# Moving two GpSimd steps of a graph-attention kernel to VectorE: the low part of one x chunk, and the flags of the non-zero rows

## The chip, the cores and the metric

One Trainium2 chip, one of its cores. The metric is device time in microseconds of one execution. The engines are named as in the profile: PE (TensorE matmuls), PEld (its weight loads), DVE (VectorE), ACT (ScalarE), POOL (GpSimd) and SP (SyncE, here only a queue that issues DMAs).

## What is computed

Sixteen batches of 512 rows with 512 features go through one graph-attention layer. Only the first 20 rows of a batch are keys and values. Cut to what matters:

```python
row_zero = v.sum(-1) == 0
q_exp = where(row_zero[..., None], 0.0, q[:, None, :])
self_feat = concat([v, q_exp], -1) @ W_self.T + b_self
output = self_feat
for d in range(2):
    A = adj_f if d == 0 else swapaxes(adj_f, 1, 2)
    A = A[:, :, :20, :]
    cond, vb = A.sum(-1), A @ w_bias + b_bias
    qh = (self_feat @ Wq[d].T + bq[d]).reshape(B, N, 16, 32)
    kh = (kv @ Wk[d].T + bk[d]).reshape(B, 20, 16, 32)      # kv = self_feat[:, :20]
    aff = einsum('bnhd,bmhd->bnhm', qh, kh) / sqrt(32)
    aff = where(cond[:, :, None, :] > 0, aff, NEG) + vb[:, :, None, :]
    w = softmax(aff)
    output += heads(w @ kv, Wout[d]) + bout[d]
return v + relu(output)
```

## The kernel before

Features lie on the 128 partitions in FC = 4 chunks, rows on the free axis. A product in full float32 precision is made of three products of float32r halves: every operand is split into a high part (a copy by ACT) and a low part (a subtraction). For x these are `xh` (ACT, L722) and `xl = x - xh` (helper `x_low`, POOL L1252; in batch 0 two of its four chunks are made on DVE, L1168).

The loop runs over the 16 batches, as a software pipeline: batch b does the softmax and the attention of batch b, and the features (`self_feat`, n = b + 1), the labels and the first score tile of the next one. The order on each engine is written by hand in one function `batch` per engine, and semaphores join them. The steps that matter here, per batch:

- PE: `scores` (L581) for the row tiles t = 1, 2, 3 of batch b, then `self_feat(n, f)` for f = 0 to 3 (L512 to L514), transposes of the weights (L595), `scores(n, t=0)`, then the attention products (L641, L651). Batches 1, 4, 7, 10 and 13 also hold `key_products` (L548), in eight units between the chunks of `self_feat`; I call them group batches. A unit writes a PSUM bank pair that ACT copies to `gh` (`evict_g`, L759) and DVE turns into `gl` (`g_low`, L986), and a later unit waits for `s_gl`.
- DVE: `shift(t)` adds the scores to z (L1030) and takes the maximum (L1032); `total(t)` sums the exponentials (L1045, L1047); `add_query` (L973), `label_sum`, `g_low`, `sf_low` (L979, L981), `label_mask` (L1024, which needs the mask load of two batches ahead), then `shift(n, 0)`.
- POOL: `sub_max` (L1271), `normalise_rest` (L1275) and `normalise` (L1283) for each tile, `x_low` of the next batch between them, then `value_rest`, `add_x` (a DMA issued from POOL that adds x into the result, L1299), `sf_low` (L1256), `bias` (L1259) four times, with `nonzero(b + 2)` (L1289) after the first.
- ACT: the exponentials (L880), the labels (L742), `row_sums` (L728), the evictions of PSUM.
- SP, in this order: the constants `load_c`, then `load_x(b + 2)`, which waits for the low parts of x (`x_lows`), `load_rows` (waits for `s_rsum`), `load_mask(b + 2)` (waits for `s_prod`, the labels), `store_out(b - 1)` (waits for `add_x` to land), `store_nonzero(b + 2)` (waits for `nonzero`), `load_rows(b + 3, 0)`, `load_nonzero(b + 2)` (waits until the store has landed), then `load_v(b + 1)`, 16 small DMAs.

Of the kernel before, what the change touches and what calls it, by code (L numbers as in the profile page):

```python
# [9 lines left out]
ALU = mybir.AluOpType  # L10
# [5 lines left out]
FC = F // P  # L16
# [28 lines left out]
def build(nc, B, a, out):  # L45
# [4 lines left out]
    with ExitStack() as ctx:  # L50
# [26 lines left out]
        rsum, nzc = sb("rsum", [P, T]), sb("nzc", [P, T])  # L77
# [15 lines left out]
        def slots(*held):  # L93
            made = {}
            for k in range(max(len(h) for h in held)):
                with ExitStack() as own:
                    for n, h in enumerate(held):
# [74 lines left out]
        s_xn0, s_xnin, s_rsum, s_nzc, s_nzst, s_nzin = (sem("rows0_in"), sem("rows_in"), sem("row_sums"), sem("nonzero_rows"), sem("nonzero_stored"),  # L172
                                                 sem("nonzero_in"))
        s_xh, s_xl, s_xl1 = sem("x_high_done"), sem("x_low_done"), sem("x_low_done1")
# [31 lines left out]
        XP = 2  # L206
# [37 lines left out]
        def x_lows(n, c):  # L244

            if n == 0:
                return s_xl, c + 1
            if n == 1:
                return (s_xl, FC + c + 1) if c < XP else (s_xl1, c + 1 - XP)
            return s_xl, FC + XP + (n - 2) * FC + c + 1  # L250

        def wt_bank(b, c):

# [702 lines left out]
        def _(dve):  # L956
# [19 lines left out]
            def sf_low(n, slot):  # L976
                f = FC - 1
                dve.wait_ge(s_sfh, n * FC + FC)
                nc.vector.tensor_tensor(gen[:, f % 2, :], gen[:, f % 2, :], sfh[:, f, :].bitcast(F32), ALU.subtract).then_inc(s_sfd, 1)  # L979
                dve.wait_ge(s_sfd, n + 1)  # L980
                nc.vector.scalar_tensor_tensor(sfl[:, f, :], nz[:], qb[:, f, bass.ds(n, 1)], gen[:, f % 2, :], ALU.mult, ALU.add).then_inc(s_sfl, 1)  # L981
# [40 lines left out]
            def label_mask(n):  # L1022
                dve.wait_ge(s_mskin, n * 16 + 16)
                nc.vector.tensor_reduce(cond[:].rearrange("p t (d m) -> p t d m", d=D), msk[:], AX_X, ALU.add).then_inc(s_cond, 1)  # L1024

            def shift(b, slot, t):
                dve.wait_ge(s_aff, b * T + (t + 1))
                dve.wait_ge(s_bx, b * T + (t + 1))
                zt = z[slot][:, t, :].rearrange("p (s e) -> p s e", s=2)
                nc.vector.tensor_tensor(zt, aff[:, t % 2, :, 0:SH], zt, ALU.add).then_inc(s_z, 1)  # L1030
                dve.wait_ge(s_z, b * T + (t + 1))
                nc.vector.tensor_reduce(mx[:, t, :], z[slot][:, t, :].rearrange("p (g m) -> p g m", m=M), AX_X, ALU.max).then_inc(s_mx, 1)  # L1032
# [137 lines left out]
            def first_batch(b, slot):  # L1170
                n, other = b + 1, 1 - slot
                shift(b, slot, 0)
                x_low(n, XP)
                shift(b, slot, 1)
                x_low(n, XP + 1)
                total(b, slot, 0)
                shift(b, slot, 2)
                total(b, slot, 1)
                shift(b, slot, 3)
                add_query(n, other, 0)  # L1180
                total(b, slot, 2)
                total(b, slot, 3)
                dve.wait_ge(s_bx, T)
                label_sum(n, 0)
                label_sum(n, 1)
                add_query(n, other, 1)
                add_query(n, other, 2)
                label_mask(n + 1)
                add_query(n, other, FC - 1)
                sf_low(n, other)  # L1190
                shift(n, other, 0)
                for j in range(HG):
                    add_sf(b, slot, j)

            def batch(b, slot, i, ahead):
                if b == 0:
                    return first_batch(b, slot)
                n, other = b + 1, 1 - slot
                next_g, pair = next_group(b) is not None, next_group(b)
                total(b, slot, 0)  # L1200
                shift(b, slot, 1)
                shift(b, slot, 2)
                total(b, slot, 1)
                if ahead == 0:
                    last_shift(b, slot, 0)
                    last_shift(b, slot, 1)
                    last_sub_max(b, slot, 3)
                    total(b, slot, 2)
                    total(b, slot, 3)
                    last_normalise(b, slot, 3)  # L1210
                    for c in LAST_ORDER[1::2]:
                        last_evict_wt(c)
                    last_out(b, slot, 1)
                    last_out(b, slot, 2)
                    last_out(b, slot, 3)
                    return
                shift(b, slot, 3)
                total(b, slot, 2)
                add_query(n, other, 0)
                total(b, slot, 3)  # L1220
                if next_g:
                    g_low(pair, 0)
                    g_low(pair, 1)
                add_query(n, other, 1)
                if next_g:
                    g_low(pair, 2)
                    g_low(pair, 3)
                add_query(n, other, 2)
                dve.wait_ge(s_bx, b * T + T)
                label_sum(n, 0)  # L1230
                label_sum(n, 1)
                if next_g:
                    g_low(pair, 4)
                    g_low(pair, 5)
                    g_low(pair, 6)
                add_query(n, other, FC - 1)
                if next_g:
                    g_low(pair, 7)
                sf_low(n, other)
                if ahead == 2:  # L1240
                    label_mask(b + 2)
                shift(n, other, 0)
                for j in range(HG):
                    add_sf(b, slot, j)
# [4 lines left out]
        def _(pool):  # L1249
            def x_low(n, c):  # L1250
                pool.wait_ge(s_xh, n * FC + (c + 1))
                nc.gpsimd.tensor_tensor(xl[:, c, :], x[:, c, :], xh[:, c, :].bitcast(F32), ALU.subtract).then_inc(s_xl, 1)  # L1252
# [27 lines left out]
            def normalise(b, slot, t):  # L1280
# [1 line left out]
                pool.wait_ge(s_wr, b * T + (t + 1))  # L1282
                nc.gpsimd.tensor_tensor(z[slot][:, t, 0:HG * P].rearrange("p (g m) -> p g m", m=MA), zt(slot, t)[:, :, 0:MA],  # L1283
                                        heads(rcp, t, MA), ALU.mult).then_inc(s_w, 1)

            def nonzero(n):
                pool.wait_ge(s_rsum, n * 2 + 2)
                pool.wait_ge(s_nzst, n * 16)
                nc.gpsimd.tensor_scalar(nzc[:], rsum[:], 0.0, 0.5, ALU.is_equal, ALU.is_lt).then_inc(s_nzc, 1)  # L1289

            def value_rest(b):
                pool.wait_ge(s_vin, b * (16 * VD) + 16 * VD)
# [23 lines left out]
            def batch(b, slot, i, ahead):  # L1316
                n, other = b + 1, 1 - slot
                if b == 0:
                    sub_max(0, 0, 0)
                    bias(0, 0, 3)  # L1320
                    x_low(1, 0)
                    sub_max(0, 0, 1)
                    normalise_rest(0, 0, 0)
                    x_low(1, 1)
                    normalise(b, slot, 0)
                else:
                    if ahead >= 1:
                        x_low(n, 0)
                        x_low(n, 1)
                    pool.wait_ge(s_pv, b * HG)  # L1330
                    normalise_rest(b, slot, 0)
                    normalise(b, slot, 0)
                    sub_max(b, slot, 1)
                    if ahead >= 1:
                        x_low(n, 2)
                sub_max(b, slot, 2)
                if b > 0 and ahead >= 1:
                    x_low(n, FC - 1)
                normalise_rest(b, slot, 1)
                normalise(b, slot, 1)  # L1340
                if ahead >= 1:
                    sub_max(b, slot, 3)
                normalise_rest(b, slot, 2)
                normalise(b, slot, 2)
                normalise_rest(b, slot, 3)
                if ahead >= 1:
                    normalise(b, slot, 3)
                value_rest(b)
                if b > 0:
                    add_x(b - 1)  # L1350
                if ahead >= 1:
                    for f in range(FC - FL):
                        sf_low(n, other, f)
                    pool.wait_ge(s_vred, n * D + D)
                    pool.wait_ge(s_cin, n * 16 + 16)
                    for t in range(T):
                        bias(n, other, t)
                        if t == 0 and ahead == 2:
                            nonzero(b + 2)
                    sub_max(n, other, 0)  # L1360
                else:
                    pool.wait_ge(s_relu, b * HG + 1)
                    nc.gpsimd.tensor_tensor(sff[b % 3][:, 0, :], sff[b % 3][:, 0, :], x[:, 0, :], ALU.add).then_inc(s_y, 1)
# [58 lines left out]
```

## Time and profile before

| | us |
|---|---|
| median of 3 runs | 607.12 |
| the three runs | 607.15, 607.12, 604.36 |
| the profiled execution, its own time | 607.15 |
| its span, first to last instruction | 605.2 |
| PE busy in the span | 586.9 |
| POOL busy | 449.4 |
| DVE busy | 440.2 |
| ACT busy | 412.6 |

The span is 1.95 us shorter than the time of the same execution; what lies around it is not in the trace. A timeline row gives the start, the duration and, in brackets, how long the engine had been idle before it and which instruction released it. A busy time of an engine is a share over stages with different limits, so the waits and the timeline of a stage are to be read beside it.

### The profile page before, as it was taken

Reading aid. Unit: us, or ns where it says so; the run is one execution under the profiler, and the core shown is the slowest. Engines: PE = TensorE matmul, PEld = TensorE weight load, DVE = VectorE, ACT = ScalarE, POOL = GpSimd, SP = SyncE. Lnnn points to the kernel's source line nnn. Section 1 sums busy time; section 2 is a strip of 40 time slices with the busy share of each in tenths; the row PEclk is TensorE's granted clock in tenths of the full one; section 3 lists DMA queues with packets and bytes.
Section 4 is the critical chain, followed back from the end, with each engine's and each line's share of the span. In section 5 each row is a group of like instructions: output and inputs, shape, how many; then the busy total and the mean of one; then the engine's idle time right before and its main releaser. Section 6 shows DMA issues by size and latency. Waiting matters only on the chain.

```text
span 605.2 us, 11305 instructions
## 1 busy us (share of the span) xinstructions
PE 586.9 (97%) x4303; PEld 497.6 (82%) x4303; DVE 440.2 (73%) x640; ACT 412.6 (68%) x829; POOL 449.4 (74%) x414
## 2 busy tenths in 40 slices
PE   9999999999999999999999999999999999999991
PEld 6987897988888888889887798988888888889870
DVE  4895787778676778767487867677786867776681
ACT  5658645886777797767658685869777676767340
POOL 0301299966898985899977689898769999768860
PEclk9999999999999999999999999999999999999997
DMA  8985425275666758274847647484828584750507
GB/s 314 429 298 146 114 80 180 84 191 127 211 186 198 186 150 225 61 224 129 252 134 211 167 153 224 115 257 131 232 64 254 137 247 137 229 152 27 142 4 209
DMA packets 42868, 106.06 MB, mean 175 GB/s; under 512 B 12478, under 2 KB 26302, under 8 KB 36414
## 3 DMA queue, kind: packets, MB, share of 16 engines
q1 hardware_dynamic: 40654, 89.61, 45.7%
q0 software_dynamic: 2160, 15.73, 13.5%
q8 instruction: 34, 0.56, 0.4%
q14 instruction: 20, 0.16, 0.1%
HBM read 85.84 MB, written 19.47 MB: 174 GB/s over the span
## 4 chain that ended last, share of the span: by engine, by line
PE 66%; DVE 8%; POOL 7%; DMA 6%; ACT 6%; SPq 3%; issue 2%; DVEq 0%; ACTq 0%
PE aff L581 28%; PE gen L512 6%; PE gen L513 6%; PE gen L514 6%; PE aff L548 4%; PE tp L595 3%; POOL z L1271 3%; DMA msk<-in_mask 2%; PE gen L641 2%; PE gen L651 2%; DVE gl L986 2%; ACT gh L759 2%; DMA sff<-in_x 2%; POOL xl L1252 2%; POOL z L1283 1%
## 5 line engine op out<-in xcount | busy, mean ns | idle before, releaser
L581 PE MATMUL aff<-gh,sfh 128*128 128x320 f32 x504 | 117.9, 315 | 1.1 <-DVE z L1030 0.9
L581 PE MATMUL aff<-gh,sfl 128*128 128x320 f32 x504 | 114.8, 309 | 0.0
L581 PE MATMUL aff<-gl,sfh 128*128 128x320 f32 x504 | 114.7, 309 | 0.0
L1271 POOL TENSOR_TENSOR z<-z,mx 128x640 f32<-128x640 f32 x63 | 82.5, 1310 | 43.0 <-DVE mx L1032 43.0
L880 ACT ACTIVATE z<-z 128x640 f32<-128x640 f32 x63 | 46.6, 740 | 95.1 <-POOL z L1271 94.9
L1259 POOL TENSOR_TENSOR z<-cb,bx 128x640 f32<-128x640 f32 x64 | 102.1, 1697 | 11.1 <-PE tp L514 10.2
L512 PE MATMUL gen<-xh,w1h 128*128 128x512 f32 x256 | 104.4, 408 | 0.6 <-POOL xl L1252 0.5
L513 PE MATMUL gen<-xl,w1h 128*128 128x512 f32 x256 | 101.2, 395 | 0.0
L514 PE MATMUL gen<-xh,w1l 128*128 128x512 f32 x256 | 101.2, 395 | 0.0
L1252 POOL TENSOR_TENSOR xl<-x,xh 128x512 fp32r<-128x512 f32 x62 | 83.2, 1376 | 24.2 <-ACT xh L722 24.2
L1256 POOL TENSOR_TENSOR sfl<-sff,sfh 128x512 fp32r<-128x512 f32 x48 | 64.6, 1479 | 42.5 <-ACT sfh L747 42.5
L581 PEld LDWEIGHTS aff<-gh,sfh 128*128 128x128 f32 x504 | 83.1, 188 | 14.5 <-issue 13.2
L742 ACT ACTIVATE prod<-msk,wb 128x160 f32<-128x160 int32 x176 | 90.1, 587 | 0.0
L1030 DVE TENSOR_TENSOR z<-aff,z 128x640 f32<-128x640 f32 x63 | 51.6, 819 | 44.9 <-PE aff L581 44.9
L581 PEld LDWEIGHTS aff<-gl,sfh 128*128 128x128 f32 x504 | 84.3, 188 | 0.0
L581 PEld LDWEIGHTS aff<-gh,sfl 128*128 128x128 f32 x504 | 84.2, 188 | 0.0
L973 DVE SCALAR_TENSOR_TENSOR sff<-nz,qb,gen 128x512 f32<-128x512 f32 x64 | 46.8, 733 | 35.7 <-PE gen L514 33.5
L1283 POOL TENSOR_TENSOR z<-z,rcp 128x512 f32<-128x512 f32 x63 | 66.9, 1062 | 4.9
L986 DVE TENSOR_TENSOR gl<-aff,gh 128x480 fp32r<-128x480 f32 (+1 forms) x96 | 51.3, 590 | 21.9 <-ACT gh L759 21.9
L747 ACT ACTIVATE sfh<-sff 128x512 fp32r<-128x512 f32 x64 | 40.3, 631 | 38.3 <-DVE sff L973 37.2
L1045 DVE TENSOR_REDUCE rcp<-z 128x32 f32<-128x640 f32 x64 | 51.9, 810 | 15.6 <-ACT z L880 15.6
L512 PEld LDWEIGHTS gen<-xh,w1h 128*128 128x128 f32 x256 | 48.1, 188 | 12.5 <-POOL xl L1252 0.9
(160 smaller groups left out, 1109.5 us busy)
## 6 DMA issues: line engine op xcount, KB each, us to landing
x<-in_x SPq DMA_DIRECT2D x16, 1024.0 KB, 6.8
xn<-in_xn SPq DMA_DIRECT2D x31, 512.0 KB, 6.7
sff<-in_x POOLq DMA_DIRECT2D x15, 1024.0 KB, 9.7
out_y<-sff SPq DMA_DIRECT2D x15, 1024.0 KB, 5.1
msk<-in_mask SPq DMA_DIRECT2D x16, 880.0 KB, 8.5
cb<-c_scratch SPq DMA_DIRECT2D x16, 320.0 KB, 4.3
nz<-nz_scratch SPq DMA_DIRECT2D x16, 256.0 KB, 3.5
wkT<-in_wkT SPq DMA_DIRECT2D x4, 512.0 KB, 7.4
```

The source lines that it names most:

```text
L512: nc.tensor.matmul(acc, lh, rh, start=first, stop=False)
L513: nc.tensor.matmul(acc, lh, rl, start=False, stop=False)
L514: return nc.tensor.matmul(acc, ll, rh, start=False, stop=last)
L581: mm = nc.tensor.matmul(aff[:, t % 2, half, 0:SH], s, g[:, b - starts[group(b)], f, half * SH:(half + 1) * SH], start=(f == 0 and i == 0), ...
L742: last = nc.scalar.activation(prod[:, :, :, l], msk[:, :, :, :, l].rearrange("p t d m -> p t (d m)"), ACT.Copy, scale=wb[:, l:l + 1])
L986: lo = nc.vector.tensor_tensor(g_part(gl, pair, u, r), g_bank(pair, u, r), g_part(gh, pair, u, r).bitcast(F32), ALU.subtract)
L1045: nc.vector.tensor_reduce(rcp[:, t, :], z[slot][:, t, :].rearrange("p (g m) -> p g m", m=M), AX_X, ALU.add).then_inc(s_sum, 1)
L1252: nc.gpsimd.tensor_tensor(xl[:, c, :], x[:, c, :], xh[:, c, :].bitcast(F32), ALU.subtract).then_inc(s_xl, 1)
L1256: nc.gpsimd.tensor_tensor(sfl[:, f, :], sff[n % 3][:, f, :], sfh[:, f, :].bitcast(F32), ALU.subtract).then_inc(s_sfl2, 1)
L1259: nc.gpsimd.tensor_tensor(z[slot][:, t, :].rearrange("p (q e) -> p q e", q=QG), cb[:].rearrange("p (q e) -> p q e", q=QG), bx[:, t].rearra ...
L1271: nc.gpsimd.tensor_tensor(zt(slot, t), zt(slot, t), heads(mx, t, M), ALU.subtract).then_inc(s_sub, 1)
L1283: nc.gpsimd.tensor_tensor(z[slot][:, t, 0:HG * P].rearrange("p (g m) -> p g m", m=MA), zt(slot, t)[:, :, 0:MA], heads(rcp, t, MA), ALU.mul ...
```

## The change

Two steps leave POOL for DVE.

1. `x_low(n, 3)`, the fourth chunk of the low part of the next x, in the batches 1 to 14. On POOL it stood between `sub_max(b, 2)` and `normalise_rest(b, 1)`. On DVE it stands between `shift(b, 1)` and `shift(b, 2)`. It counts `s_xl1` instead of `s_xl`, and `x_lows`, which tells PE and SP what to wait for, is changed to match.
2. `nonzero(b + 2)`, the flags of the rows whose sum is not zero, in the batches 0 to 13. On POOL it stood after the first of four `bias` steps. On DVE it stands after `sf_low(n)` and ahead of `label_mask(b + 2)` (in batch 0 `label_mask` comes earlier and `shift(n, 0)` follows). DVE's own form of the step compares with `not_equal`; the helper was there already for batches 0 and 1.

```diff
@@ x_lows
-            return s_xl, FC + XP + (n - 2) * FC + c + 1
+            return (s_xl, FC + XP + (n - 2) * (FC - 1) + c + 1) if c < FC - 1 else (s_xl1, XP + n - 1)
@@ DVE, first_batch
                 sf_low(n, other)
+                nonzero(n + 1, True)
                 shift(n, other, 0)
@@ DVE, batch
                 shift(b, slot, 1)
+                if ahead >= 1:
+                    x_low(n, FC - 1)
                 shift(b, slot, 2)
...
                 sf_low(n, other)
                 if ahead == 2:
+                    nonzero(b + 2, True)
                     label_mask(b + 2)
@@ POOL
-            def nonzero(n):
-                pool.wait_ge(s_rsum, n * 2 + 2)
-                pool.wait_ge(s_nzst, n * 16)
-                nc.gpsimd.tensor_scalar(nzc[:], rsum[:], 0.0, 0.5, ALU.is_equal, ALU.is_lt).then_inc(s_nzc, 1)
@@ POOL, batch
                 sub_max(b, slot, 2)
-                if b > 0 and ahead >= 1:
-                    x_low(n, FC - 1)
                 normalise_rest(b, slot, 1)
...
                         bias(n, other, t)
-                        if t == 0 and ahead == 2:
-                            nonzero(b + 2)
```

On POOL, in batch 1 and alike in every batch up to 14, these steps stood in a row around the third `sub_max`:

```order
L1271 TENSOR_TENSOR z<-z,mx 128x640 [waits max_done]
L1252 TENSOR_TENSOR xl<-x,xh 128x512 [waits x_high_done]
L1271 TENSOR_TENSOR z<-z,mx 128x640 [waits max_done]
L1252 TENSOR_TENSOR xl<-x,xh 128x512 [waits x_high_done]
L1275 TENSOR_TENSOR zr<-z,rcp 128x128 [waits recip_done]
L1283 TENSOR_TENSOR z<-z,rcp 128x512 [waits rest_weights_done]
L1271 TENSOR_TENSOR z<-z,mx 128x640 [waits max_done]
```

Now (the same functions have other line numbers on POOL):

```order
L1275 TENSOR_TENSOR z<-z,mx 128x640 [waits max_done]
L1256 TENSOR_TENSOR xl<-x,xh 128x512 [waits x_high_done]
L1275 TENSOR_TENSOR z<-z,mx 128x640 [waits max_done]
L1279 TENSOR_TENSOR zr<-z,rcp 128x128 [waits recip_done]
L1287 TENSOR_TENSOR z<-z,rcp 128x512 [waits rest_weights_done]
L1275 TENSOR_TENSOR z<-z,mx 128x640 [waits max_done]
```

The second of the two `xl` rows is gone, so the fourth `sub_max` follows the third more closely. On DVE the row appears between two shifts of the same batch; this is the changed kernel:

```order
L1030 TENSOR_TENSOR z<-aff,z 128x640 [waits bias_done,scores_ready]
L1032 TENSOR_REDUCE mx<-z 128x32 [waits z_done]
L1168 TENSOR_TENSOR xl<-x,xh 128x512 [waits x_high_done]
L1030 TENSOR_TENSOR z<-aff,z 128x640 [waits bias_done,scores_ready]
L1032 TENSOR_REDUCE mx<-z 128x32 [waits z_done]
L1045 TENSOR_REDUCE rcp<-z 128x32 [waits exp_done]
```

What moved is the one L1168 row; all around it is as before. At the end of a batch, again on DVE in the changed kernel, the flags stand between the low part of the features and the mask sum:

```order
L979 TENSOR_TENSOR gen<-gen,sfh 128x512 [waits sf_high_done]
L981 SCALAR_TENSOR_TENSOR sfl<-nz,qb,gen 128x512 [waits sf_low_part]
L965 TENSOR_SCALAR nzc<-rsum 128x4 [waits nonzero_stored,row_sums]
L1024 TENSOR_REDUCE cond<-msk 128x160 [waits mask_in]
L1030 TENSOR_TENSOR z<-aff,z 128x640 [waits bias_done,scores_ready]
```

The L965 row is the one that was added there; PE, ACT and SP have the same instructions in the same order as before.

## Rows read from the trace of the kernel before

**Rows 1.** The page, part 1: busy time and share of every engine.
```profile
PE 586.9 (97%) x4303; PEld 497.6 (82%) x4303; DVE 440.2 (73%) x640; ACT 412.6 (68%) x829; POOL 449.4 (74%) x414
```

**Rows 2.** Waits of the PE: waiter <- releaser: us in total, times, longest us.
```profile
PE aff L581 <- DVE z L1030: 0.9, 1, 0.9
PE aff L548 <- DVE gl L986: 0.9, 4, 0.3
```

**Rows 3.** The chain that ended last, in order of time: start us, us, what.
```profile
237.98 3.52 PE aff L581 x24
...
339.68 3.51 PE aff L581 x24
...
438.24 3.52 PE aff L581 x24
```

**Rows 4.** Timeline, PE, batch 4: start, us, operation, [idle before it <- releaser].
```profile
223.17 2.05 PE L548 MATMUL aff<-bd,wq 64*128 64x120 f32 x32
...
232.22 0.40 PE L514 MATMUL gen<-xh,w1l 128*128 128x512 f32 x1
232.80 2.28 PE L548 MATMUL aff<-bd,wq 64*128 64x120 f32 x32 [0.18 <-DVE gl L986]
```

**Rows 5.** Timeline, POOL, batch 4.
```profile
213.74 1.28 POOL L1271 TENSOR_TENSOR z<-z,mx 128x640 f32<-128x640 f32 x1 [0.99 <-DVE mx L1032]
214.98 1.30 POOL L1252 TENSOR_TENSOR xl<-x,xh 128x512 fp32r<-128x512 f32 x1
...
217.99 1.27 POOL L1271 TENSOR_TENSOR z<-z,mx 128x640 f32<-128x640 f32 x1
```

**Rows 6.** Timeline, ACT, batch 4.
```profile
216.93 2.03 ACT L742 ACTIVATE prod<-msk,wb 128x160 f32<-128x160 int32 x4
219.29 0.74 ACT L880 ACTIVATE z<-z 128x640 f32<-128x640 f32 x1 [0.34 <-POOL z L1271]
```

**Rows 7.** Timeline, DVE, batch 4.
```profile
211.99 0.82 DVE L1030 TENSOR_TENSOR z<-aff,z 128x640 f32<-128x640 f32 x1 [1.84 <-PE aff L581]
...
216.37 0.82 DVE L1032 TENSOR_REDUCE mx<-z 128x32 f32<-128x640 f32 x1
```

**Rows 8.** Timeline, DVE, batch 0: its two x_low steps.
```profile
77.42 0.68 DVE L1168 TENSOR_TENSOR xl<-x,xh 128x512 fp32r<-128x512 f32 x1
...
80.93 1.64 DVE L1168 TENSOR_TENSOR xl<-x,xh 128x512 fp32r<-128x512 f32 x1
```

**Rows 9.** Timeline, POOL, batch 0, the sub_max that ran into the second of them.
```profile
81.98 1.72 POOL L1271 TENSOR_TENSOR z<-z,mx 128x640 f32<-128x640 f32 x1
```

**Rows 10.** Timeline, DVE, end of batch 4: label_mask.
```profile
239.89 1.98 DVE L1024 TENSOR_REDUCE cond<-msk 128x160 f32<-128x1760 int32 x1
```

**Rows 11.** Timeline, SP queue, from the end of batch 4.
```profile
234.53 0.33 SPq L277 DMA_DIRECT2D nz_scratch<-nzc  x1
...
255.28 0.33 SPq L270 DMA_DIRECT2D x<-in_x  x1
...
257.44 0.38 SPq L284 DMA_DIRECT2D msk<-in_mask  x1
```

**Rows 12.** Timeline, SP queue, batch 5: the row flags are stored.
```profile
272.81 0.43 SPq L277 DMA_DIRECT2D nz_scratch<-nzc  x1
```

**Rows 13.** Chain, batch 6: the mask load, from issue to landing.
```profile
288.90 14.90 DMA msk<-in_mask
```

**Rows 14.** The page, part 6: the mask load's size and median us to landing.
```profile
msk<-in_mask SPq DMA_DIRECT2D x16, 880.0 KB, 8.5
```

**Rows 15.** The mask load issued at 388.94, in batch 9: its landing.
```profile
DMA to landing us min/median/max: 10.9/10.9/10.9
```

**Rows 16.** Timeline, DVE, end of batch 6.
```profile
303.83 1.99 DVE L1024 TENSOR_REDUCE cond<-msk 128x160 f32<-128x1760 int32 x1 [3.75 <-DMA msk<-in_mask]
```

**Rows 17.** Timeline, ACT, batch 7.
```profile
308.79 0.74 ACT L880 ACTIVATE z<-z 128x640 f32<-128x640 f32 x1 [7.18 <-POOL z L1271]
...
320.98 0.74 ACT L880 ACTIVATE z<-z 128x640 f32<-128x640 f32 x1 [0.20 <-POOL z L1271]
```

## The prediction, made before the changed kernel was run

> **What bounds the kernel now.** I read the page first. PE is busy 586.9 of 605.2 us, the other engines between 412.6 and 449.4 [rows 1], so work taken from POOL is worth something only where PE waits for what POOL releases. The waits of PE are few. One for a shift of DVE cost 0.9 us, and four for `gl` together 0.9 us [rows 2]. I therefore looked at the beat rather than at the sums. The chain of waits shows the first score tile of batches 5, 8 and 11 at 237.98, 339.68 and 438.24 us [rows 3]. Each stretch holds one group batch and two others. They took 101.70 and 98.56 us, so the first is 3.14 us over the second. Two things can be won: the small `gl` waits in each group batch, and this one excess.
>
> The **small wait** is seen in batch 4. An undisturbed block of `key_products` takes 2.05 us. The last block takes 2.28 us and has 0.18 us of idle PE ahead of it [rows 4], so this place costs 0.18 + 0.23 = 0.41 us. Its releaser is `gl`, which hangs on ACT's eviction, and that on ACT's fourth exponential at 219.29, which waited 0.34 us for POOL's fourth `sub_max` [rows 6]. POOL ran that one at 217.99, right behind a row that held `x_low` at 214.98 and the two normalising steps [rows 5].
>
> The **excess** starts with a DMA. The mask load of batch 6 was issued at 288.90 and landed 14.90 us later [rows 13], where the median of all is 8.5 [rows 14]. DVE's `label_mask` stood 3.75 us waiting for it [rows 16], and `shift(n, 0)` is queued behind. POOL's `sub_max` and ACT's exponential followed late (7.18 us idle), and batch 7's fourth exponential came at 320.98 [rows 17]. Against batch 4's, at 219.29 [rows 6], that is 101.69 us, the same 3.13 over the beat of 98.56. So the delay reaches PE through that exponential, with nothing of it made up behind.
>
> **The change, part by part.** *x_low off POOL.* It takes 1.30 us there [rows 5]. The fourth `sub_max` cannot use all of that, since it needs DVE's maximum, ready at 216.37 + 0.82 = 217.19 [rows 7]. It can start 217.99 - 217.2 = 0.8 us earlier and end near 218.5. ACT is in its labels until 216.93 + 2.03 = 218.96, so the exponential goes from 219.29 to 218.96: 0.33 us [rows 6]. The next limit is ACT, and the wait won back is 0.33 of the 0.41 us. In the batches that are not group batches PE has no such wait and the step is hidden; there only `add_x` goes out up to 0.8 us earlier.
>
> The wait for `gl` occurs four times [rows 2], in batches 1, 4, 7 and 10; in batch 13 the keys are for two batches and PE shows none. 4 x 0.33 = **1.3 us**.
>
> *x_low on DVE.* It stands ahead of `shift(b, 2)`, which had 1.84 us of idle time before it, waiting for PE [rows 7]. DVE's own two such steps took 0.68 and 1.64 us [rows 8]. Both fit, so the cost to PE is bounded by 0 from below and, if the cover were gone, by 1.64 x 14 = 23 us; I take 0, for the cover is there in all undisturbed batches. The longer one stood beside a busy POOL, whose next `sub_max` took 1.72 instead of 1.27 us [rows 9, 5]. This costs POOL 0.45 us in a batch, ahead of a step that had been idle for 0.99 us [rows 5]: hidden.
>
> The Trainium skill ("SBUF — State Buffer", section "SBUF: two separate sides") says that a DVE operation with two SBUF inputs and a GpSimd operation lock each other out for a whole instruction. The rows just named agree with that. By that rule the worst case is a full POOL step ahead of it, 1.27 + 0.68 = 1.95 us, 0.11 over the cover [rows 5, 8, 7].
>
> *nonzero.* For the four-column step the nearest rows are far wider, down to 0.68 us on DVE [rows 8]; between 0 and 0.68 I take 0.2, because it has 4 columns and not 512. It delays `label_mask`, 239.89 in batch 4 [rows 10], and the shift behind it by as much; the second score tile of PE does not wait for that shift, and the third comes 3.5 us later, the length of one tile [rows 3], so PE pays 0. SP is a queue: it stored the flags at 234.53 in batch 4 [rows 11], and now cannot before 239.89 + 0.2 = 240.1, 5.6 us later, with `load_rows`, `load_nonzero`, `load_v`, `load_x` and `load_mask` of the same queue behind. One batch later the same run of issues took from 272.81 [rows 12] to the mask at 288.90 [rows 13], 16.1 us. A group batch's successor adds one issue, 0.5 us by estimate from the 0.33 to 0.43 us of such issues [rows 11, 12] and the gap between two. 240.1 + 16.6 = 256.7, ahead of the 257.44 at which the mask load went anyway [rows 11], since it waits for ACT's labels. Cost 0, with 0.7 us to spare. In other batches the flags are stored at 272.81, behind `store_out`, when the moved step is long done.
>
> *The late mask.* In batch 6 the mask load is behind the queue, which starts from the landing of `add_x` a batch before; that now starts up to 0.75 us earlier. The need is 0.2 us later. With the same 14.9 us of landing the lateness is 3.75 - 0.75 + 0.2 = 3.2 us at worst, and less if the load escapes some of the traffic that it met. The matching load in batch 9 landed in 10.9 us [rows 15], and with that there is no wait at all: 288.90 + 10.9 = 299.8, before DVE was ready at 303.83 - 3.75 = 300.08 [rows 16]. The third of the shown runs, 604.36, is 2.8 us below the profiled one, about the 3.14 of the excess, so the kernel before seems to do without it in one run of three.
>
> **The sum** is against the profiled execution, 607.15 us, which is the median of the runs (607.12) but for 0.03. With the excess gone and the small waits shortened: 607.15 - 3.14 - 1.3 = **602.7 us**.
>
> **Rivals.** *(A) The mask is as late as before.* Then three group batches give 3 x 0.33 = 1.0 us, and batch 7 gives what its fourth exponential gains: 0.20 us for the POOL wait [rows 17] and about 0.6 for a mask that is 0.55 us less late. 607.15 - 1.8 = 605.3 us. For it: two of three runs seem to hold the excess. Against it: one load of the 16 in the trace.
>
> *(B) The port.* The moved step meets POOL in every batch and stretches both enough that the fourth `sub_max` gains nothing. The 1.3 us are lost: 604.0 without a late mask, 607.1 with one. It decides from 0.99 us of delay on POOL; seen was 0.45. The rule of the skill named above is what would bring it about.
>
> *(C) Nothing moves.* PE is the bound, the four waits have another last releaser, and the mask is late: 606.9.
>
> *(D) Slower: the flags hold up SP.* The 0.7 us to spare ahead of the mask load after a group batch are used up, because the store of the flags lands late or `load_v` is slow. From about 2 us over, the mask comes as late as in batch 6, in up to four batches more (2, 5, 8, 11). If two are hit, at the 3.1 us that one cost: 605.3 + 6.2 = 611.5; one alone ends at 608.4. Against it speaks that ACT's labels and not the queue set that load.
>
> **How the numbers follow.** A measurement of this kernel can tell about 0.5% from no change, 3.0 us: faster is below 604.1, slower above 610.2. Chances: forecast 0.45, A 0.29, B 0.11 (two thirds of it just under 604.1), C 0.07, D 0.08. Faster is 0.45 + 0.07 = 0.52. Slower is D where two or more masks are hit, with some doubt added from unseen places: 0.08. The same is the other 0.40. The range goes from 601.8 (all of the 0.41 us is won at each place, and some more at the end) to 606.9, which takes in A, B and C and leaves out D.
>
> **What would show it.** Right: the beat from batch 5 to 8 near 98.2 us and that from 8 to 11 too; in batch 4 no idle PE ahead of the last key block; ACT's fourth exponential there without a wait for POOL; L1168 at 0.7 to 1.6 us, still with an idle DVE ahead of the third shift; the mask load of batch 5 issued at the same distance from the score tile as now (257.44 - 237.98 = 19.5 us). A DMA wait of `label_mask` of about 3 us would be A, several of them D. An idle PE ahead of the last key block as before would be B or C, and the length of L1168 tells these two apart. The forecast is wrong above all if the late mask is no accident of one load but set by the order of the queues.

## The result and the profile after

| | before | changed |
|---|---|---|
| median, us | 605.74 (4 runs, 604.31 to 607.15) | 615.86 (4 runs, 615.56 to 616.0) |
| ratio to before | | 1.0167, 95% interval 1.0133 to 1.02 |
| span of the profiled execution, us | 605.2 | 615.0 (its own time 617.11) |

A run more than 1.5% above the fastest of its kernel counts as slow, and medians, ranges and ratios leave it out. The ratio with its interval is estimated from all runs left, and need not be exactly that of the two medians.

The change makes the kernel 1.7% slower. I had forecast 602.7 us and a range of 601.8 to 606.9; the time is 9 us above its upper end, and the sign is wrong. The page of the changed kernel, parts 1 and 4 (busy time and share, then the shares of the chain that ended last):

```profile
PE 589.0 (96%) x4303; PEld 497.8 (81%) x4303; DVE 480.3 (78%) x668; ACT 410.8 (67%) x829; POOL 434.2 (71%) x386
...
PE 48%; DVE 17%; POOL 14%; ACT 13%; issue 3%; SPq 1%; DMA 1%; DVEq 0%
```

Against [rows 1], POOL is relieved by 15.2 us (449.4 to 434.2), as intended. DVE however is busy for 40.1 us more (440.2 to 480.3), though it got only 14 more `x_low` steps and 14 four-column steps. And the chain runs over PE for only 48% of the span; it was 66% before. The waits of PE, the counterpart of [rows 2] (waiter, releaser, us in total, times, longest):

```profile
PE aff L548 <- DVE gl L986: 4.6, 7, 1.0
PE aff L581 <- DVE z L1030: 3.7, 4, 0.9
```

Four waits for a shift where there had been one, and 4.6 us on `gl` instead of 0.9. The beat shows where they fall. The windows view gives, for each stretch, the length and then the busy time of PE, PEld, DVE, ACT and POOL, each with its count of instructions, then PE's clock, the DMA share and GB/s. I cut the stretches at the first score tile of a batch, from that of batch 2 to that of batch 5. Before:

```profile
139.19:169.00 29.81, 29.81 (x208) 25.76 (x205) 22.41 (x31) 21.32 (x45) 23.67 (x23) 1.00 0.60 157
169.00:198.80 29.80, 29.80 (x207) 25.75 (x205) 21.66 (x29) 21.28 (x45) 28.10 (x27) 1.00 0.66 192
198.80:237.74 38.94, 38.76 (x336) 32.98 (x334) 29.96 (x44) 30.88 (x65) 32.69 (x31) 1.00 0.72 197
```

After:

```profile
139.90:169.70 29.80, 29.80 (x208) 25.74 (x205) 23.31 (x33) 21.29 (x45) 22.30 (x22) 1.00 0.62 168
169.70:199.84 30.14, 30.03 (x208) 25.74 (x206) 25.08 (x31) 21.08 (x45) 25.53 (x25) 1.00 0.62 183
199.84:241.78 41.94, 39.64 (x336) 33.12 (x333) 34.83 (x46) 30.64 (x65) 33.36 (x29) 1.00 0.65 177
```

The first stretch is unchanged, the second is 0.34 us longer, and the third, which is the group batch 4, takes 41.94 us instead of 38.94. PE is idle for 2.3 us of it. The pattern comes back in batches 7 and 10 (41.99 and 42.00 us) and, smaller, in batch 13 (40.30 instead of 38.34 us). DVE's busy time in that third stretch is 4.9 us more. Its timeline (start, duration, operation, idle before it) names the row:

```profile
171.66 2.93 DVE L965 TENSOR_SCALAR nzc<-rsum 128x4 f32<-128x4 f32 x1
...
201.80 4.41 DVE L965 TENSOR_SCALAR nzc<-rsum 128x4 f32<-128x4 f32 x1
206.12 1.97 DVE L1024 TENSOR_REDUCE cond<-msk 128x160 f32<-128x1760 int32 x1
208.02 0.81 DVE L1030 TENSOR_TENSOR z<-aff,z 128x640 f32<-128x640 f32 x1
```

L965 is the step that makes the flags: 128 partitions by 4 columns. It takes 2.93 us at the end of batch 2 and 4.41 us at the end of batch 3, ahead of `label_mask` (L1024) and `shift(n, 0)` (L1030). POOL at the same times:

```profile
168.19 6.36 POOL L1263 TENSOR_TENSOR z<-cb,bx 128x640 f32<-128x640 f32 x4
...
199.83 6.35 POOL L1263 TENSOR_TENSOR z<-cb,bx 128x640 f32<-128x640 f32 x4
209.76 1.27 POOL L1275 TENSOR_TENSOR z<-z,mx 128x640 f32<-128x640 f32 x1 [3.59 <-DVE mx L1032]
```

The first two rows are the four `bias` steps of a batch, run without a gap from 168.19 to 174.55 and from 199.83 to 206.18. L965 ends at 174.59 and 206.21, within 0.04 us of the end of each row. So in these batches the flags on DVE do not start until POOL has run out of `bias` steps. In group batches the four steps are over by then. The spread of L965 over all 16 (min/median/max in ns) is

```profile
L965 DVE TENSOR_SCALAR nzc<-rsum x16: 161/1859/4412, 38.2 to 547.8; 128x4 f32<-128x4 f32 x16
```

One batch breaks the pattern. At the end of batch 0 the flags met a running `bias` row too, and waited for one step of it only. DVE, POOL, and then the lengths of the single `bias` steps, first of this row and then of the one at 199.83:

```profile
103.81 0.79 DVE L965 TENSOR_SCALAR nzc<-rsum 128x4 f32<-128x4 f32 x1
...
99.95 6.14 POOL L1263 TENSOR_TENSOR z<-cb,bx 128x640 f32<-128x640 f32 x4
...
L1263 POOL TENSOR_TENSOR z<-cb,bx x4: 1547/1566/1573, 99.9 to 104.5; 128x640 f32<-128x640 f32 x4
...
L1263 POOL TENSOR_TENSOR z<-cb,bx x4: 1777/1804/1835, 199.8 to 204.4; 128x640 f32<-128x640 f32 x4
```

L965 was done at 104.60, and the row ran on to 106.09. Neither row has a gap, but the records of its steps overlap by different amounts: four steps of 1.57 us in 6.14 us make 0.04 us of overlap at each joint, four of 1.80 us in 6.35 us make 0.29. I come back to this below, under "Which joints let DVE in".

**What it leads to.** The shift of batch 4 starts at 208.02 and POOL's `sub_max` stands 3.59 us waiting for its maximum. ACT's exponentials of batch 4 follow:

```profile
211.07 0.74 ACT L880 ACTIVATE z<-z 128x640 f32<-128x640 f32 x1 [7.66 <-POOL z L1275]
...
217.00 0.74 ACT L880 ACTIVATE z<-z 128x640 f32<-128x640 f32 x1 [0.39 <-POOL z L1275]
...
219.59 0.73 ACT L880 ACTIVATE z<-z 128x640 f32<-128x640 f32 x1
...
223.38 0.72 ACT L880 ACTIVATE z<-z 128x640 f32<-128x640 f32 x1
```

The first one is at 211.07, 11.23 us after the stretch began at 199.84; before it was at 205.88, 7.08 us after 198.80. That is 4.15 us late. From it to the fourth, ACT then works with hardly a wait (12.31 us, against 13.41 before), so it makes up 1.1 us and the fourth is 23.54 us into the batch instead of 20.49. The 3.05 us that are left are the 3.0 us by which the group batch is longer. PE's own waits in this stretch are

```profile
213.92 0.56 PE L581 MATMUL aff<-gh,sfh 128*128 128x320 f32 x2 [0.94 <-DVE z L1030]
...
226.47 2.29 PE L548 MATMUL aff<-bd,wq 64*128 64x120 f32 x32 [1.00 <-DVE gl L986]
...
236.83 2.28 PE L548 MATMUL aff<-bd,wq 64*128 64x120 f32 x32 [0.32 <-DVE gl L986]
```

The second score tile still did not wait. The fourth one did, 0.94 us, for the shift of the second, which is late behind `shift(4, 0)`; this is the wait that occurs four times in the table above. After it the key products wait for the evictions behind the late exponential, and it is these that bring the delay to the full 3.0 us. That second part is the path of the late mask in [rows 16, 17], with another cause at its head.

### The profile page after: what moved, and what is told of

The parts are those of the page before. It is cut to its first block, busy times and chain, and to the rows that moved or that the text cites. A ratio compares the mean times of both kernels' runs of the same rounds, so it can differ in the third digit from the quotient of the medians.

```text
span 615.0 us, 11305 instructions
## 1 busy us (share of the span) xinstructions
PE 589.0 (96%) x4303; PEld 497.8 (81%) x4303; DVE 480.3 (78%) x668; ACT 410.8 (67%) x829; POOL 434.2 (71%) x386
## 4 chain that ended last, share of the span: by engine, by line
PE 48%; DVE 17%; POOL 14%; ACT 13%; issue 3%; SPq 1%; DMA 1%; DVEq 0%
PE aff L581 16%; ACT prod L742 5%; PE gen L512 5%; PE gen L513 5%; PE gen L514 5%; DVE nzc L965 5%; PE aff L548 5%; POOL z L1275 4%; POOL xl L1256 3%; DVE cond L1024 2%; ACT z L880 2%; POOL z L1287 2%; PE tp L595 2%; POOL sfl L1260 2%; ACT xn L728 2%
## 5 line engine op out<-in xcount | busy, mean ns | idle before, releaser
L1275 POOL TENSOR_TENSOR z<-z,mx 128x640 f32<-128x640 f32 x63 | 87.4, 1388 | 67.9 <-DVE mx L1032 67.9
L1263 POOL TENSOR_TENSOR z<-cb,bx 128x640 f32<-128x640 f32 x64 | 100.2, 1706 | 11.1 <-PE tp L514 10.2
L1256 POOL TENSOR_TENSOR xl<-x,xh 128x512 fp32r<-128x512 f32 x48 | 63.7, 1341 | 25.3 <-ACT xh L722 25.3
L1030 DVE TENSOR_TENSOR z<-aff,z 128x640 f32<-128x640 f32 x63 | 50.6, 803 | 21.1 <-PE aff L581 21.0
L548 PEld LDWEIGHTS aff<-bd,wq 64*128 64x128 f32 x768 | 45.5, 187 | 15.7 <-DVE gl L986 11.3
```

Source lines behind the costliest of these rows:

```text
L548: mm = nc.tensor.matmul(bank[:, hg % 2, d], wq[rows, hg, d, f * P:(f + 1) * P], bd[rows, hg * D + d, 0:sizes[pair]], start=True, stop=True)
L1263: nc.gpsimd.tensor_tensor(z[slot][:, t, :].rearrange("p (q e) -> p q e", q=QG), cb[:].rearrange("p (q e) -> p q e", q=QG), bx[:, t].rearra ...
L1275: nc.gpsimd.tensor_tensor(zt(slot, t), zt(slot, t), heads(mx, t, M), ALU.subtract).then_inc(s_sub, 1)
```

## The experiments

My theory T after this: the flags on DVE are locked out by POOL's row of steps, and that delays the shift; `x_low` is harmless. Its first rival R: `x_low` fills DVE's idle time and is at fault. All ratios below are to the kernel before, run on the same chip in the same job (medians 604.24, 604.36 and 604.44 us in the three jobs). Where I subtract the medians of two changed kernels, they can come from different jobs; the changed kernel's 615.86 us was measured beside a kernel before of 605.74.

### One part at a time

**`x_low` alone.** The flags back on POOL:

```diff
@@ DVE, batch
-                    nonzero(b + 2, True)
@@ POOL, batch
+                        if t == 0 and ahead == 2:
+                            nonzero(b + 2)
```

> Only x_low(n, 3) goes to DVE; the row flags stay on POOL. Theory T (the flags on DVE, L965, wait out POOL's row of bias steps and delay label_mask and the shift behind it; x_low is harmless): 603 to 605 us, the stretch of three batches from batch 5 to 8 near 98.3 us, x_low on DVE 0.7 to 1.3 us long. Rival R (the x_low step on DVE is at fault, since it fills the idle time ahead of the third shift): over 611 us and a stretch of 101 us or more.

Measured: 602.33 us, ratio 0.9967 (0.9947 to 0.9987), the least bit faster than before. DVE's moved step and the shift behind it, in batch 4:

```profile
210.04 0.72 DVE L1168 TENSOR_TENSOR xl<-x,xh 128x512 fp32r<-128x512 f32 x1
211.96 0.82 DVE L1030 TENSOR_TENSOR z<-aff,z 128x640 f32<-128x640 f32 x1 [1.20 <-PE aff L581]
```

It took 0.72 us out of the 1.84 of idle time, and 1.20 us of it are left. POOL's fourth `sub_max` and ACT's fourth exponential of the batch:

```profile
217.24 1.28 POOL L1273 TENSOR_TENSOR z<-z,mx 128x640 f32<-128x640 f32 x1 [0.49 <-DVE mx L1032]
```

```profile
218.82 0.73 ACT L880 ACTIVATE z<-z 128x640 f32<-128x640 f32 x1
```

POOL now stands waiting for DVE's maximum, and the exponential has no wait: it is ACT that sets it. The same stretch as above, batch 4, in the windows view:

```profile
198.78:237.26 38.48, 38.48 (x335) 32.91 (x333) 30.70 (x45) 30.78 (x65) 31.32 (x30) 1.00 0.68 193
```

38.48 us, and PE busy for all of it; before it was 38.94. So the small wait of [rows 4] went, and it was worth 0.46 us here and as much in batch 10 (38.48 instead of 38.95). This part of the prediction holds, R falls. Its profiled execution, the slowest of the twelve (607.01 us), happened to hold two late masks, 7.0 us of waiting together. The first, in batch 6:

```profile
303.22 1.99 DVE L1024 TENSOR_REDUCE cond<-msk 128x160 f32<-128x1760 int32 x1 [3.87 <-DMA msk<-in_mask]
```

**The flags alone.** `x_low` back on POOL, the flags on DVE:

```diff
@@ DVE, batch
                 shift(b, slot, 1)
-                if ahead >= 1:
-                    x_low(n, FC - 1)
                 shift(b, slot, 2)
@@ POOL, batch
                 sub_max(b, slot, 2)
+                if b > 0 and ahead >= 1:
+                    x_low(n, FC - 1)
```

> Only the row flags go to DVE; x_low(n, 3) stays on POOL. Theory T: 615 to 619 us, L965 near 2.9 us and 4.4 us in the two batches ahead of and in front of a group batch and 0.2 us in group batches; the stretch of three batches 102 us or a little more, as POOL has 1.3 us less slack to catch up. Rival R (x_low is at fault): 605 to 607 us.

Measured: 620.91 us, ratio 1.0268 (1.0237 to 1.03), 1.9 us above the top of what I expected. The waits of PE:

```profile
PE aff L581 <- DVE z L1030: 4.4, 8, 0.9
PE gen L512 <- POOL xl L1254: 4.1, 8, 0.5
```

PE now waits eight times for the very `x_low` that the change moves. So in a kernel whose POOL starts late in a batch, moving `x_low` is worth 620.91 - 615.86 = about 5 us; in the kernel before it is worth 1.9. The flags cost 16.7 us alone (620.91 - 604.24) and 13.5 beside the moved `x_low` (615.86 - 602.33).

### Which batches pay

The flags on DVE in some batches and on POOL in the others (in batch 0 on POOL in all three kernels here), `x_low` on DVE in all:

```diff
@@ DVE, batch
-                    nonzero(b + 2, True)
+                    if b > 0 and b % 3 == 0:
+                        nonzero(b + 2, True)
@@ POOL, batch
+                        if t == 0 and ahead == 2 and not (b > 0 and b % 3 == 0):
+                            nonzero(b + 2)
```

> The flags on DVE only in batches 3, 6, 9, 12, just ahead of a group batch, where L965 took 4.4 us. Theory T: these carry nearly all of the loss, about 3 us in each of four group batches behind them: 613 to 615.5 us. If the loss were shared between the places by the length of the wait (4.4 to 2.9): near 610 us.

Measured: 609.72 us, ratio 1.0088 (1.0061 to 1.0115), 7.4 us over `x_low` alone. This is 3.3 us below what theory T gave and where the rival, a loss shared by the length of the wait, has it. With `b % 3 == 2`:

> The flags on DVE only in batches 2, 5, 8, 11, where L965 took 2.9 us and no group batch follows. Theory T: the next batch's slack hides it (the beat was 30.15 instead of 29.80 us): 602 to 605 us. Shared by length: near 607.5 us.

Measured: 603.99 us, ratio 0.9986 (0.997 to 1.0003), 1.7 us over it. L965 took 2.9 to 3.0 us in both kernels, and the losses are 7.4 and 1.7 us, where one shared by length would have given near 607.5 us here. So the place counts, as theory T has it, more than the length. With `b % 3 == 1`, the group batches:

> The changed kernel with the flags on DVE only in the group batches 1, 4, 7, 10, 13 (where L965 took 0.2 us, since POOL waits for ACT's row sums just then in other places) and on POOL in all others. Theory T (only a locked-out L965 costs): 601.5 to 604 us, as x_low alone. Theory Q (the late store of the flags holds up the SP queue after a group batch, the slower rival of the prediction): 606 us or more with DMA waits of label_mask.

Measured: 603.12 us, ratio 0.9979 (0.9961 to 0.9996), no loss that these runs can tell. The slower rival of the prediction (SP held up behind a group batch) did not come about: the flags took 0.16 us there and the beat stayed at 29.8 and 38.5 us from batch 2 to batch 12. The trace has one late mask, 3.41 us at 500.00, at the end of batch 12; the run of `x_low` alone, with the flags on POOL, had its second one there as well (3.13 us at 501.77).

So theory T missed the size in the first of the three (I had expected 613 to 615.5 us). The parts, 7.4, 1.7 and 0.8 us, do not add up to 13.5. L965 and POOL's `bias` row at the end of batch 3 in that kernel, DVE first:

```profile
200.90 2.99 DVE L965 TENSOR_SCALAR nzc<-rsum 128x4 f32<-128x4 f32 x1
```

```profile
197.47 6.37 POOL L1263 TENSOR_TENSOR z<-cb,bx 128x640 f32<-128x640 f32 x4
```

L965 took 2.99 us here, not 4.41: the `bias` row started 3.43 us ahead of it and ended at 203.84. In the changed kernel the row started at 199.83, only 1.97 us ahead. There POOL is late already, because the flags of batch 2 had held up its work for batch 3. One lock-out makes the next one longer. The group stretch of batch 4 shows it: 40.54 us here against 41.94 in the changed kernel and 38.48 without a lock-out. That is the likely reason why both together cost more than the sum.

### What locks the step out

**Another form of the step.** A `tensor_tensor` of two SBUF inputs, as `x_low` is one, in place of `tensor_scalar`:

```diff
-                nc.vector.tensor_scalar(nzc[:], rsum[:], 0.0, None, ALU.not_equal).then_inc(s_nzc, 1)
+                nc.vector.tensor_tensor(nzc[:], rsum[:], zero4[:], ALU.not_equal).then_inc(s_nzc, 1)
```

(`zero4` is a tile of zeros that DVE sets once at the start; its lines are left out here.)

> The changed kernel with the flags made by a tensor_tensor of two SBUF inputs (the sums and a zero tile) in place of tensor_scalar, in the same place. Theory T1 (it is the form: a two-input step gets in at the next end of a POOL step, as x_low does): L965's step 0.2 to 1.8 us, 605 to 609 us. Theory T2 (it is the row of POOL steps with no wait between them, whatever the form): 2.9 and 4.4 us as in the changed kernel, 615 to 616 us.

Measured: 615.82 us, ratio 1.0186 (1.0159 to 1.0212). The step, min/median/max in ns:

```profile
L968 DVE TENSOR_TENSOR nzc<-rsum,zero x16: 155/1943/4440, 37.5 to 546.7; 128x4 f32<-128x4 f32 x16
```

The form makes no difference; T2 holds, T1 falls.

**Real gaps in POOL's row.** Each `bias` waits until the one before it is done:

```diff
             def bias(n, slot, t):
+                if n >= 1 and t > 0:
+                    pool.wait_ge(s_bx, n * T + t)
```

> The changed kernel, but each bias step of POOL waits until the one before it is done, so that the row of four has real gaps. Theory G (DVE's step gets in only where POOL has a gap between two steps): L965 at most 1.8 us (the rest of one bias step), 603 to 607 us. Theory W (POOL keeps the port as long as it has work of any kind): L965 2.9 and 4.4 us as before, 615 us or more.

Measured: 604.16 us, ratio 1.0001 (0.9973 to 1.0029), runs from 601.8 to 608.4. L965 at the end of batch 2, and the `bias` row beside it:

```profile
171.29 0.16 DVE L965 TENSOR_SCALAR nzc<-rsum 128x4 f32<-128x4 f32 x1
```

```profile
167.81 6.79 POOL L1265 TENSOR_TENSOR z<-cb,bx 128x640 f32<-128x640 f32 x4
```

The step takes 0.16 us in the middle of the row. The gaps cost POOL 6.79 - 6.36 = 0.43 us a batch, hidden. Three waits in the code of another engine bring back 11.7 us (615.86 - 604.16). The median is still 1.8 us above that of `x_low` alone, and this rest is not explained by a test. It does not lie in the group batches, of which batch 4 took 38.46 us with PE busy throughout:

```profile
199.15:237.61 38.46, 38.46 (x336) 32.90 (x333) 30.76 (x46) 30.75 (x64) 31.97 (x28) 1.00 0.66 181
...
L965 DVE TENSOR_SCALAR nzc<-rsum x16: 161/164/1098, 37.9 to 537.9; 128x4 f32<-128x4 f32 x16
```

The 0.16 us are luck in part: in the rows behind batch 0 the step came up within 0.08 us of the end of a `bias` step, so the gap was there at once. At the end of batch 0 it came up in the middle of one and took 1.10 us, the rest of that step.

**Waits without gaps.** The same place, a wait that has long been met:

```diff
             def bias(n, slot, t):
+                if n >= 1 and t > 0:
+                    pool.wait_ge(s_cin, n * 16 + 16)
```

> The changed kernel, but each bias step has a wait that is met long before (the load of the constants), so the row of four has waits in its code and no gap in time. Theory G (it takes a real gap): L965 about 2.9 and 4.4 us as in the changed kernel, 614 to 617 us. Theory C (any wait in POOL's code lets DVE in between two steps): L965 at most 1.8 us, 602 to 605 us.

Measured: 616.02 us, ratio 1.0178 (1.0143 to 1.0213).

```profile
170.49 2.92 DVE L965 TENSOR_SCALAR nzc<-rsum 128x4 f32<-128x4 f32 x1
```

```profile
167.02 6.35 POOL L1265 TENSOR_TENSOR z<-cb,bx 128x640 f32<-128x640 f32 x4
```

As in the changed kernel. A wait in the code does not let DVE in by itself; where it made a gap in time, DVE got in.

**Another place.** Both steps on DVE, the flags behind `shift(n, 0)`:

```diff
-                if ahead == 2:
-                    nonzero(b + 2, True)
-                    label_mask(b + 2)
+                if ahead == 2:
+                    label_mask(b + 2)
                 shift(n, other, 0)
+                if ahead == 2:
+                    nonzero(b + 2, True)
```

> Both steps on DVE, but the flags behind shift(n, 0), when POOL's bias steps are over. Theory T: L965 at most 1.5 us (one sub_max of POOL in its way), label_mask starts on time, 603 to 605.5 us. Rival S (the flags on DVE cost time by being late for the SP queue, wherever they stand): 612 us or more, with DMA waits of label_mask.

Measured: 606.73 us, ratio 1.0023 (0.9994 to 1.0051), single runs from 602.0 to 609.9. The low end is theory T's, the median is 1.2 us above its range. In 14 of 16 cases L965 took 0.16 or 0.17 us, for the `bias` steps were over. But in its profiled execution `label_mask` waited twice for a late mask:

```profile
DVE cond L1024 <- DMA msk<-in_mask: 4.6, 2, 2.4
```

After the first of these, DVE was late in the next batch too, and the step met POOL at work again. DVE, then POOL:

```profile
399.22 0.82 DVE L1032 TENSOR_REDUCE mx<-z 128x32 f32<-128x640 f32 x1
399.95 4.47 DVE L965 TENSOR_SCALAR nzc<-rsum 128x4 f32<-128x4 f32 x1
```

```profile
394.29 6.37 POOL L1264 TENSOR_TENSOR z<-cb,bx 128x640 f32<-128x640 f32 x4
400.39 1.50 POOL L1276 TENSOR_TENSOR z<-z,mx 128x640 f32<-128x640 f32 x1
401.62 2.77 POOL L1257 TENSOR_TENSOR xl<-x,xh 128x512 fp32r<-128x512 f32 x2
408.06 0.63 POOL L1280 TENSOR_TENSOR zr<-z,rcp 128x128 f32<-128x128 f32 x1 [3.68 <-DVE rcp L1047]
```

It waited from 399.95 over the rest of the `bias` row, a `sub_max` and two `x_low` steps, until POOL itself had to wait at 404.4, for 4.47 us. The group batch behind it took 41.79 us instead of 38.48. After the second late mask the same happened again (4.07 us at 501.97). So the place behind the shift is free only as long as nothing is late, and where something is, it makes it worse.

**Which joints let DVE in.** Batch 0 and the moved `x_low` show that a row without a gap is not closed as such. `x_low` at 183.01 in the changed kernel took 1.24 us: it waited for the `normalise` running from 182.64 to 183.70 and got in ahead of the `sub_max` that had started at 183.66. I compared all places in the twelve traces where L965 or L1168 waited for POOL, by how much the record of the next POOL step overlaps that of the one before it. At each of the joints where DVE got in, some 60 without a gap, the overlap was at most 0.05 us (0.04 in the two cases named); at each of the 66 at which it had to go on waiting it was 0.13 us or more (0.29 in the `bias` row at 199.83, 0.27 between `sub_max` and `x_low` above). This holds for both steps and for both forms of L965. The longer overlap is not an effect of the waiting DVE, as the kernel before has the long `bias` records in the same batches (1.79 us for the first step at 198.07). What makes POOL's steps overlap more in one row than in another was not tried, and the lengths of POOL's records are rough.

### The spread above 602 us

My prediction counted on the late mask being gone. SP issues the mask last of three loads; here it goes ahead of x, with the flags on POOL and `x_low` on DVE:

```diff
-                    load_x(b + 2)
                     sp.wait_ge(s_rsum, b * 2 + 5)
                     load_rows(b + 2, 1)
                     if b > 0:
                         sp.wait_ge(s_prod, (b + 2) * LG)
                         load_mask(b + 2)
+                    load_x(b + 2)
```

> x_low alone on DVE, and the SP queue issues load_rows and load_mask ahead of load_x, so that the mask no longer shares the DMA engines with the 1 MB load of x ahead of it. Theory M (the spread of the runs above 602 us is the late mask, by traffic ahead of it): median 601.5 to 602.5 us, no DMA wait of label_mask, highest run under 604.5 us. Rival (the lateness comes from the DMA of add_x behind it or from the queue's start): median and spread as for x_low alone, 602.3 us with runs at 607.

Measured: 601.98 us, ratio 0.9946 (0.9926 to 0.9967), all twelve runs between 601.3 and 602.6. The page, part 4 (the chain, shares by engine) and part 6 (KB, median us to landing):

```profile
PE 90%; DVE 3%; POOL 2%; DMA 1%; ACT 0%; issue 0%; SPq 0%; DVEq 0%
...
msk<-in_mask SPq DMA_DIRECT2D x16, 880.0 KB, 7.2
```

The chain is 90% PE. No `label_mask` waits for a DMA; the load of x now comes late at times (2.0 to 3.7 us of waiting at ACT's first copy of it in three batches), and PE does not feel it. The mask load that was late before, issued at 288.90 and 0.9 us behind that of x, landed after 14.90 us; here it is issued at 286.92, 0.5 us ahead of that of x, and landed after 6.9 us. The 12 runs of `x_low` alone had gone up to 607.0, and of the 16 runs of the kernel before beside this one 5 lay over 606 us. So the results are those of theory M. The order was not tried apart from the moment: the mask no longer waits for the low parts of x either, and against PE's beat that load is issued 0.8 us earlier (20.6 instead of 21.4 us behind the first score tile of batch 6). This is the fastest version seen, 2.5 us below the kernel before beside it. What it gains over `x_low` alone is 0.35 us in the median, and above all the runs that fell behind.

## Why the prediction was wrong

- **PE bounds the kernel, and what counts are its few waits.** Right, and it is also how the loss shows: PE's waits for a shift and for `gl` went from 1.8 to 8.3 us.
- **`x_low` off POOL, 0.33 us in each of four group batches.** The mechanism is right (in the run of `x_low` alone the exponential is set by ACT, as foreseen). The size was 0.46 us where it was measured, the whole of the wait of [rows 4] and a little more; the whole part was worth 1.9 us (604.24 - 602.33) instead of 1.3.
- **`x_low` on DVE at no cost.** Right: 0.72 us in undisturbed batches of the run with it alone, inside the idle time of [rows 7].
- **The flags: "between 0 and 0.68 I take 0.2, because it has 4 columns and not 512."** This is the step that failed. It measured 0.16 us where POOL had no row of steps running and 2.9 to 4.4 us in eight batches where it had (0.79 in batch 0), and cost 13.5 us of kernel time. I priced the step by its size and bounded it by a row for a step without a neighbour. The row that told of the danger was in front of me, 1.64 instead of 0.68 us beside a busy POOL [rows 8], and I weighed it for the other step only. The Trainium skill ("SBUF — State Buffer", section "Who interferes with whom") counts `tensor_scalar` among the operations that can take the port pair shared with GpSimd. Trace and runs agree that the two engines shut each other out; they differ from a wait for one instruction at most, as L965 waited from within one `bias` step over the two behind it, 4.41 us, and the measurement decides.
- **"The second score tile of PE does not wait for that shift ..., so PE pays 0."** The second tile did not wait even then, but PE did not pay 0: the fourth tile waited 0.94 us for the second tile's shift, and the rest of the 3.0 us came by the exponentials and the key products, the path that I had described for the late mask. The term holds for a delay of 0.2 us (group batches alone: 603.12 us) and not for 3 to 4.
- **The late mask gone.** The guess on the median was good, and not for the reason given: 18 of the 23 runs of the kernel before beside `x_low` alone lie under 606 us, so most runs do without the excess, with the change or without it. In the changed kernel there was no DMA wait of `label_mask`, but with that mask's deadline 3 us later this says little.
- **The rivals.** B was the port, but on `x_low` and worth 1.3 us; D put the flags' cost on the SP queue. Neither held a lock-out of the flags themselves, so the range ended 9 us short. The forecast 602.7 us is near what `x_low` alone gives, 602.33; as its 3.14 us for the mask were not the work of the change, that nearness is luck.

## What to carry to other kernels

A small step is not a cheap one where another engine can lock it out: look at what that engine runs at that very moment, and whether its steps follow each other without a gap. Where such a step must stay, give the neighbour's row real gaps or put the step where the neighbour waits anyway, which helps only while nothing is late; here three waits turned 616 into 604 us. And move the parts of a change one by one: here one was worth 1.9 us and the other cost 13.5.

## What the runs showed of the hardware that I had not expected

- A DVE step of 4 columns stood up to 4.4 us behind POOL steps that start every 1.5 us without a gap; it got in at a gap left by a wait for the step before (0.16 us) and not where a wait in the code had long been met (2.92 us). It was the same for `tensor_scalar` and for `tensor_tensor` with two SBUF inputs.
- Not every row without a gap does this. Where the records of two POOL steps overlapped by 0.05 us or less DVE got in between them, and where they overlapped by 0.13 us or more it did not, in all twelve traces.
- What stays open: why POOL's steps overlap more in some rows than in others, and whether the overlap is the cause or only goes along with it.
- A late load can be one of order: with the mask issued ahead of x (and 0.8 us earlier where it had been late), the spread of twelve runs fell from 5.8 to 1.3 us, though the bytes are the same.
